# Cross attentions with packed outputs, denominators spread by transfers, maxima turned one step later, and a third row buffer in the last experts

### Which function is being tuned?

```python
cos, sin = _rope_cos_sin(max(Sq, Sk), D)
...
q = q * cq + _rotate_half(q) * sq_
k = k * ck + _rotate_half(k) * sk_
scores = jnp.einsum('bqhd,bkhd->bhqk', q, k) / jnp.sqrt(jnp.float32(D))
scores = jnp.where(mask == 0, jnp.float32(-1e+30), scores)
attn = jax.nn.softmax(scores, axis=-1)
ctx = jnp.einsum('bhqk,bkhd->bqhd', attn, v).reshape(B, Sq, E)
return ctx @ Wo + bo
...
topv, topi = jax.lax.top_k(gate_logits, K)
topv = topv / jnp.sum(topv, axis=-1, keepdims=True)
onehot = (topi[..., None] == jnp.arange(E)).astype(x.dtype)
w = jnp.einsum('nk,nke->ne', topv, onehot)
h = jax.nn.selu(jnp.einsum('nh,ehf->enf', xf, exp_wi) + exp_bi[:, None, :])
out_e = jnp.einsum('enf,efh->enh', h, exp_wo) + exp_bo[:, None, :]
```

### What was edited?

Four parts. (1) `sum` and `norm` leave TensorE and GpSimd: transfers bring the row of sums of each head as a 128 x 16 tile (`rc`) and the outputs of the four heads, packed without gaps, into `op`; VectorE takes the reciprocal; one transfer writes it to memory and one reads it back repeated over the 16 partitions of a head (`rs`); VectorE multiplies once for two groups. That is seven transfers for a group. (2) `out` and the bias then take two packed blocks in place of four wide ones. (3) `turn` comes after the first `max` of the next group, and `peak` has one small instruction less. (4) In the last experts there are three row buffers, rows are asked for three tiles ahead, and the first two tiles' first weights are asked for after the scatter, each behind its rows.

```diff
+NORM_STEPS = 5
+
+MOVES = 1 + HG + 2
...
-    def maxima(self, g, b, begin=0, end=2 * HG * QC + 2):
+    def maxima(self, g, b, begin=0, end=2 * HG * QC + 2, alone=False):
+
         for i in range(begin, min(end, 2 * HG * QC)):
             self.add("max", b=b, g=g, k=i)
+            if self.to_turn:
+                self.add("turn", **self.to_turn.pop())
             yield
         if end > 2 * HG * QC:
             self.add("peak", b=b, g=g)
             yield
-            self.add("turn", b=b, g=g)
+            if alone:
+                self.add("turn", b=b, g=g)
+            else:
+                self.to_turn.append(dict(b=b, g=g))
             yield
...
     def normalise(self, g, b):
-        self.add("sum", b=b, g=g)
+
+        for kind in ("sum", "rec", "spread"):
+            self.add(kind, b=b, g=g)
+            yield
         yield
-        self.add("norm", b=b, g=g)
+        if g % 2:
+            self.add("norm", b=b, g=g)
         yield
...
+        a.op, a.rs = a.ot[:, 0:DC, :], a.ot[:, DC:2 * DC, :]
+        a.bvr = a.z[:, 0:DC * P].rearrange("p (c n) -> p c n", c=DC)
...
+def head_sum_sp(kn, a, u):
+
+    sp, z_full, m_full, moved = kn.nc.sync, kn.sema("z_full"), kn.sema("m_full"), kn.sema("moved", DMA)
+    sp.wait_ge(z_full.sem, z_full.at(u.n + 1))
+    if u.n:
+        sp.wait_ge(moved.sem, moved.at(MOVES * u.n))
+    if u.b:
+        outs = [x for x in a.plan.units if x.kind == "out" and x.b == u.b - 1]
+        sp.wait_ge(m_full.sem, m_full.at(outs[-1].m + 1))
+    elif a.p and u.g == 0:
+
+        for f in range(a.p.RING):
+            kept = kn.sema(f"p_k{f}", DMA)
+            sp.wait_ge(kept.sem, kept.at(a.p.stores[f]))
+    sp.dma_start(a.rc[:], a.z[HD::P // HG, :]).then_inc(moved.sem, DMA)
+    for j in range(HG):
+        to, of = HG * HD * (u.g % 2) + HD * j, P // HG * j
+        sp.dma_start(a.op[to:to + HD, u.g // 2, :], a.z[of:of + HD, :]).then_inc(moved.sem, DMA)
+
+
+def head_spread_sp(kn, a, u):
+
+    sp, r_full, moved = kn.nc.sync, kn.sema("r_full"), kn.sema("moved", DMA)
+    sums = kn.dram["sums"]
+    sp.wait_ge(r_full.sem, r_full.at(u.n + 1))
+    sp.wait_ge(moved.sem, moved.at(MOVES * u.n + 1 + HG))
+    sp.dma_start(sums.rearrange("j (a c) -> (j a) c", a=P // HG), a.rc[:]).then_inc(moved.sem, DMA)
+    sp.wait_ge(moved.sem, moved.at(MOVES * u.n + 2 + HG))
+    lo = HG * HD * (u.g % 2)
+    sp.dma_start(a.rs[lo:lo + HG * HD, u.g // 2, :],
+                 sums.rearrange("j (a n) -> j a n", a=1).to_broadcast([HG, HD, T])).then_inc(moved.sem, DMA)
...
-        elif u.kind == "sum":
-            pool.wait_ge(m_free.sem, m_free.at(u.m + 1))
-            if u.n:
-                before = [x for x in plan.units if x.kind == "norm"][u.n - 1]
-                pool.wait_ge(m_full.sem, m_full.at(before.m + 1))
-            pool.tensor_tensor(
-                a.r[:].rearrange("p (k n) -> p k n", n=P // HG),
-                kn.cst["ones"][:, 0:1].to_broadcast([P, T]).rearrange("p (k n) -> p k n", n=P // HG),
-                a.rc[:].rearrange("p (k a) -> p k a", a=1).to_broadcast([P, HG * QC, P // HG]),
-                ALU.mult).then_inc(r_full.sem, 1)
...
             mxp, mx = a.mxp[:, u.g % 2, :, :], a.mx
             kn.settle(dve, "dve_own", dve.tensor_tensor(mx[:, 0, :], mxp[:, 0, :], mxp[:, 1, :], ALU.max))
-            kn.settle(dve, "dve_own", dve.tensor_scalar(mx[:, 0, :], mx[:, 0, :], -1.0, None, ALU.mult))
-            split3(kn, dve, "dve_own", cst["ones"][:, 0:HG * QC], mx[:, 1, :], mx[:, 0, :],
-                   [a.nm[:, k, :] for k in range(3)], False).then_inc(nm_full.sem, 1)
+            kn.settle(dve, "dve_own", dve.tensor_scalar(a.nm[:, 0, :], mx[:, 0, :], -1.0, None, ALU.mult))
+            kn.settle(dve, "dve_own", dve.scalar_tensor_tensor(mx[:, 1, :], mx[:, 0, :], -1.0, a.nm[:, 0, :], ALU.mult, ALU.subtract))
+            kn.settle(dve, "dve_own", dve.tensor_tensor(a.nm[:, 1, :], mx[:, 1, :], cst["ones"][:, 0:HG * QC], ALU.mult))
+            dve.tensor_tensor(a.nm[:, 2, :], mx[:, 1, :], a.nm[:, 1, :], ALU.subtract).then_inc(nm_full.sem, 1)
...
-        elif u.kind == "sum":
-            dve.wait_ge(m_full.sem, m_full.at(u.m + 1))
-            if u.n:
-                dve.wait_ge(r_full.sem, r_full.at(u.n))
-            dve.reciprocal(a.rc[:], a.m_slot[u.m % 2][:, 0:HG * QC]).then_inc(m_free.sem, 1)
+        elif u.kind == "rec":
+            dve.wait_ge(moved.sem, moved.at(MOVES * u.n + 1 + HG))
+            dve.reciprocal(a.rc[:], a.rc[:]).then_inc(r_full.sem, 1)
         elif u.kind == "norm":
-            dve.wait_ge(m_full.sem, m_full.at(u.m + 1))
-            if a.p and u.n == 0:
-
-                for f in range(a.p.RING):
-                    kept = kn.sema(f"p_k{f}", DMA)
-                    dve.wait_ge(kept.sem, kept.at(a.p.stores[f]))
-            if u.b:
-                dve.wait_ge(m_full.sem, m_full.at(outs[TT * u.b - 1].m + 1))
-            dve.tensor_tensor(a.ot[:, u.g, :], a.z[:], a.m_slot[u.m % 2][:, 0:T], ALU.mult).then_inc(m_free.sem, 1)
+            dve.wait_ge(moved.sem, moved.at(MOVES * 2 * (u.n + 1)))
+            dve.tensor_tensor(a.op[:, u.g // 2, :], a.op[:, u.g // 2, :], a.rs[:, u.g // 2, :], ALU.mult).then_inc(ot_full.sem, 1)
...
-        elif u.kind == "sum":
-            slot = take_m(u.m)
-            pe.wait_ge(z_full.sem, z_full.at(u.n + 1))
-            for c in range(QC):
-                m = pe.matmul(slot[:, HG * c:HG * c + HG], a.z[:, P * c:P * c + P], a.one_sum, start=True, stop=True)
-            m.then_inc(m_full.sem, 1)
-        elif u.kind == "norm":
-            slot = take_m(u.m)
-            pe.wait_ge(r_full.sem, r_full.at(u.n + 1))
-            for c in range(QC):
-                m = pe.matmul(slot[:, P * c:P * c + P], a.r[:, P * c:P * c + P], cst["ident"][:], start=True, stop=True)
-            m.then_inc(m_full.sem, 1)
         elif u.kind == "out":
             slot = take_m(u.m)
             if u.k == 0:
-                done = [x for x in plan.units if x.kind == "norm" and (x.b, x.g) == (u.b, NG - 1)][0]
-                pe.wait_ge(m_free.sem, m_free.at(done.m + 1))
-            for g in range(NG):
-                m = pe.matmul(slot[:, 0:D], a.ot[:, g, P * u.k:P * u.k + P], a.woa[:, g, :], start=g == 0, stop=g == NG - 1)
+                pe.wait_ge(ot_full.sem, ot_full.at(DC * (u.b + 1)))
+            for c in range(DC):
+                m = pe.matmul(slot[:, 0:D], a.op[:, c, P * u.k:P * u.k + P], a.wo[:, c, :], start=c == 0, stop=c == DC - 1)
             m.then_inc(m_full.sem, 1)
...
             act.wait_ge(pv_done.sem, pv_done.at(u.n + 1))
             if n:
-                act.wait_ge(m_free.sem, m_free.at(norms[n - 1].m + 1))
+                act.wait_ge(moved.sem, moved.at(MOVES * (n - 1) + 1 + HG))
             act.copy(a.z[:], a.pv[:]).then_inc(z_full.sem, 1)
...
-        a.xt, a.xtT = sb("xt", [P, 2, D + 1]), sb("xtT", [P, 2, DC, P])
+        a.xt, a.xtT = sb("xt", [P, 3, D + 1]), sb("xtT", [P, 2, DC, P])
...
     def rows(m):
         row = pool.value_load(a.tile_row[0:1, m:m + 1], min_val=0, max_val=GATED_ROWS - P)
-        if m >= 2:
-            pool.wait_ge(t_full.sem, t_full.at(m - 1))
-            pool.wait_ge(dest_made.sem, dest_made.at(m - 1))
-        pool.dma_start(a.xt[:, m % 2, :], kn.dram["xregion"][bass.ds(row, P), :]).then_inc(xl[m % 2].sem, DMA)
+        if m >= 3:
+            pool.wait_ge(t_full.sem, t_full.at(m - 2))
+            pool.wait_ge(dest_made.sem, dest_made.at(m - 2))
+        pool.dma_start(a.xt[:, m % 3, :], kn.dram["xregion"][bass.ds(row, P), :]).then_inc(xl[m % 3].sem, DMA)
 
     pool.wait_ge(routed.sem, routed.at(1))
-    for m in range(2):
-        weights(m)
     pool.wait_ge(scatter.sem, scatter.at(CHOICES * NT))
     for m in range(2):
         rows(m)
+        weights(m)
+    rows(2)
     def back_to(m):
         pool.wait_ge(dest_made.sem, dest_made.at(m + 1))
         pool.wait_ge(y_free.sem, y_free.at(NT + m + 1))
...
     for m in range(a.M):
         if m + 2 < a.M:
-            rows(m + 2)
             weights(m + 2)
+        if m + 3 < a.M:
+            rows(m + 3)
```

More of the change, by code:

```diff
@@ L469, in __init__ @@
         self.set_of = {}
-        self.units, self.count = [], {}
+        self.units, self.count, self.to_turn = [], {}, []
         self.lead = 8 if mask else 12
@@ L492, in add @@
             u.s = self.next("s")
-        elif kind in ("max", "turn", "sum", "norm", "out", "bias"):
+        elif kind in ("max", "turn", "out", "bias"):
             u.m = self.next("m")
-        if kind in ("pv", "turn", "sum", "norm", "take", "peak"):
+        if kind in ("pv", "turn", "sum", "rec", "spread", "norm", "take", "peak"):
             u.n = self.next(kind)
@@ L592, in lay_out @@
         v = self.project(0, (), "v")
-        for n, _ in enumerate(self.maxima(0, 0)):
+        for n, _ in enumerate(self.maxima(0, 0, alone=True)):
             if n % 2:
@@ L635, in lay_out_ready @@
         self.add("prep", k=0)
-        for _ in self.maxima(0, 0):
```

(49 more changed lines are left out.)

32 lines of the change are left out of this document (11 added, 21 removed).

### What does the profiler show before the change?

The page is one execution under the profiler, slowest core; times in us unless marked ns, Lnnn a source line. Parts: engine busy times, 40 slices in busy tenths (PEclk is TensorE's granted clock), DMA queues, the critical chain, the costliest instruction groups (busy, mean ns, idle before and its releaser), DMA issues.

```text
span 3969.3 us, 54222 instructions
## 1 busy us (share of the span) xinstructions
PE 3534.6 (89%) x19368; PEld 1902.5 (48%) x19368; DVE 2212.0 (56%) x3645; ACT 2053.0 (52%) x4490; POOL 704.4 (18%) x748
## 2 busy tenths in 40 slices
PE   5899999988689999998799799999997979987997
PEld 3334343335333333333588333333326856687886
DVE  6766666737667777773401477777743032264333
ACT  2566666653236666666333266667671322254554
POOL 2111111001234432000302131210002010022322
PEclk7999999999789999999799699999997989998998
DMA  8132323005654342100864654644207521042454
GB/s 190 49 85 65 85 65 84 18 26 187 171 173 98 103 93 66 34 18 5 262 222 160 183 150 101 173 102 101 60 1 256 182 91 66 1 139 97 174 172 163
DMA packets 291653, 443.55 MB, mean 112 GB/s; under 512 B 49803, under 2 KB 216915, under 8 KB 289211
## 3 DMA queue, kind: packets, MB, share of 16 engines
q1 hardware_dynamic: 220342, 279.80, 25.3%
q0 software_dynamic: 29568, 104.65, 7.6%
q10 hardware_dynamic: 41477, 55.63, 4.9%
HBM read 286.96 MB, written 153.52 MB: 111 GB/s over the span
## 4 chain that ended last, share of the span: by engine, by line
PE 66%; DVE 17%; issue 6%; DMA 4%; ACT 4%; POOL 2%; SPq 1%; ACTq 0%; POOLq 0%; DVEq 0%
PE pv L1295 14%; DVE mxp L1134 11%; PE m L1259 11%; PE s L1281 9%; PE h L2767 4%; PE h L2342 4%; PE y L2351 3%; PE y L2775 3%; PE m L1316 2%; PE y L1753 2%; PE s L1733 2%; PE s L1226 2%; PE m L1308 1%; PE s L1243 1%; PE m L1302 1%
## 5 line engine op out<-in xcount | busy, mean ns | idle before, releaser
L1134 DVE TENSOR_REDUCE mxp<-m 128x1 f32<-128x802 f32 x1536 | 1445.5, 987 | 490.7 <-PE m L1259 489.0
L1386 ACT ACTIVATE e_t<-s 128x512 f32<-128x512 f32 (+1 forms) x2496 | 1357.6, 598 | 623.4 <-PE s L1281 622.3
L1281 PE MATMUL s<-qaug,kaug 100*128 100x512 bf16 (+1 forms) x2496 | 861.4, 384 | 14.7 <-ACT e_t L1386 11.8
L1259 PE MATMUL m<-kaug,qaug 97*128 97x401 bf16 x3072 | 804.4, 344 | 63.6 <-DVE mxp L1134 21.5
L1295 PE MATMUL pv<-e_t,v 128*32 128x512 f32 (+1 forms) x4992 | 667.6, 607 | 0.2
L1281 PEld LDWEIGHTS s<-qaug,kaug 100*128 100x128 bf16 (+1 forms) x2496 | 235.1, 100 | 683.5 <-ACT e_t L1386 483.9
L1259 PEld LDWEIGHTS m<-kaug,qaug 97*128 97x128 bf16 x3072 | 273.8, 99 | 459.4 <-DVE mxp L1134 224.0
L1079 POOL TENSOR_TENSOR r<-ones,rc 128x512 f32<-128x512 f32 x48 | 50.0, 1041 | 1455.3 <-DVE rc L1158 1455.3
L2837 ACT ACTIVATE ez<-h,b 128x128 f32<-128x128 f32 x440 | 120.1, 388 | 172.8 <-PE h L2767 149.9
L1295 PEld LDWEIGHTS pv<-e_t,v 128*32 128x32 f32 (+1 forms) x4992 | 98.3, 108 | 216.0 <-ACT e_t L1386 149.2
L2229 DVE SCALAR_TENSOR_TENSOR y<-y,b 128x256 f32<-128x256 f32 x39 | 16.6, 425 | 308.9 <-PE y L2351 308.9
(11 more groups left out here) (376 smaller groups left out, 3891.1 us busy)
## 6 DMA issues: line engine op xcount, KB each, us to landing
w<-in_L_w POOLq DMA_DIRECT2D x78, 1024.0 KB
w<-in_L_w SPq DMA_DIRECT2D x24, 1024.0 KB
xregion<-zero ACTq DMA_DIRECT2D x10, 2056.0 KB, 11.9
kaug<-kparts SPq DMA_DIRECT2D x16, 1200.8 KB
kaug<-kready SPq DMA_DIRECT2D x32, 600.4 KB
kaug<-kready SPq DMA_DIRECT2D x16, 1200.8 KB
vn<-values SPq DMA_DIRECT2D x8, 1536.0 KB
values<-p_vb ACTq DMA_DIRECT2D x21, 512.0 KB
```

The costliest lines, as they stand in the source:

```text
L1134: dve.tensor_reduce(a.mxp[:, u.g % 2, half, n:n + 1], a.m_slot[u.m % 2][:].rearrange("p (a n) -> p a n", a=2)[:, :, 0:PIECE + 1], AX.XY, A ...
L1259: m = pe.matmul(slot[:, 512 * k:512 * k + PIECE + 1], a.qaug[0:R_MAX, u.g, j, P * qc:P * qc + P], a.kaug[0:R_MAX, u.g, j, k0:k0 + PIECE + ...
L1281: pe.matmul(slot[0:KW[u.k], :], a.kaug[0:R_ALL, u.g, u.j, P * u.k:P * u.k + KW[u.k]], a.qaug[0:R_ALL, u.g, u.j, :], start=True, stop=True) ...
L1386: act.activation(a.e_t[0:KW[u.k], e % 2, u.j, :], a.s_slot[u.s % 3][0:KW[u.k], :], ACT.Exp).then_inc(s_free.sem, 1)
```

### How long did it take before?

| what | value |
|---|---|
| median of three executions | 3974.27 us (3968.09 to 3975.69) |
| the profiled execution | 3970.46 us, its span 3969.3 us |
| busy over the span | PE 89%, DVE 56%, ACT 52%, POOL 18% |
| from 110 to 873 us (attention of layer 0) | PE 730.76 us busy of 763, DVE 499.79, ACT 511.84 |
| from 1090 to 1868 us (layer 1) | PE 723.22 us busy of 778, DVE 536.95, ACT 485.73 |
| from 1800 to 1850 us (its last groups) | PE 45.73 us busy of 50, DVE 19.07, ACT 38.00 |
| from 2215 to 2984 us (layer 2) | PE 719.47 us busy of 769, DVE 528.48, ACT 485.15 |
| from 3600 to 3969 us (experts of layer 3) | PE 310.74 us busy of 369 |
| PE idle before the first tile of these experts | 15.25 us |

### What happened to the run time?

New time over old: 0.9764, so faster.

| | before | after |
|---|---|---|
| median | 3971.18 us (3967.85 to 3975.69, 4 runs) | 3876.16 us (3873.91 to 3884.42, 4 runs) |
| ratio after to before | | 0.9764, 95% interval 0.9752 to 0.9776 |
| span of the profiled execution | 3969.3 us | 3876.7 us |
| PE busy over the span | 3534.6 us | 3409.0 us |

The kernel is 95 us faster. Where the 92.6 us between the two profiled spans lie is found by cutting both traces at the same instructions: the starts of the first `max` and the last `out` of each attention, and those of the first and the last up projection of the last experts.

What follows compares the result with a forecast made beforehand. The prediction took TensorE to bound the kernel where the change acts, busy 723.22 of 778 us in layer 1's attention. Its terms, 138 + 30 - 10 - 40 + 4 = 122 us gained, gave 3852 us, range 3812 to 3900.

Steps and rivals of the forecast that it cites:

- TensorE's work: Three attentions: both turnings of the sums go, the output projection halves; 150 us less, 12 buying nothing, so 138 gained.
- The maxima turned one step later: Attention: a `max` covers the small VectorE chain TensorE waits for, 44.9 us in 48 turns; 30 us gained.
- The ends of the attentions: From the sums' first turning to the output projection: about 8 us in place of 4.6; three ends cost 10 us.
- The shared queue and the other engines' pace: Attention: transfers share SP's queue with key loads, and VectorE and ScalarE release TensorE later; 40 us lost.
- The third row buffer: Last experts: removes at most waits after the first tile; of 21.6 us about 15 stay, so 4 us gained.
- The strongest way to the other side: Reciprocal behind key loads in SP's queue: VectorE held 4 us in each of 48 groups, 190 us lost, 4000 us total.

### Why was the prediction right in its direction and nearly in its size?

The main cause is TensorE's time. In the three attentions TensorE was busy for 95, 93 and 94% of the time before, and the change took 115.1 us of work from it: no products to turn the sums and turn their reciprocals back, and an output projection of two packed blocks in place of four wide ones. With that work put back as products that nobody waits for, and all else as after, the kernel took 113 us more, and was slower than before. The prediction, 3852 us in a range of 3812 to 3900, counted on this; 3876.16 us was measured, a gain of 95 us where 122 were forecast. That it came so near is in part luck: three terms were too good, by 25, 13 and 14 us, and two too bad, by 5 and 17. They were, one by one:

- TensorE's work, forecast 150 us less, of which 12 would buy nothing, so 138. This term was too large. Measured: 115.1 us less busy time, and 113 us more in the kernel's time with the work put back. The 150 were summed from the busy times of single lines, 45.9 + 54.6 + about 50. Lines overlap: the first product of a line begins while those of the line before still run, so the lines' busy times fell by 45.9 + 54.6 + 39.3 = 139.8 us and the engine's by 115.1 in the attentions. For the same reason half of the projection's products left 59.7 us of 99.0, and not half. The Trainium skill, "Perfetto Trace Analysis", section "Identifying the Most-Contended Engine", says that the busy share of matmuls is no good measure of how close a kernel is to its roofline, as pipelined instructions look smaller. No run here tests that; for the price of removed work the engine's busy time served, 115.1 us against 113.
- The maxima turned one step later, forecast 30 us. Measured: with this undone alone, the kernel took 17 us more (about 8 either way); TensorE's wait for VectorE's small chain went from 44.9 us before the change to 16.9, and back to 41.2 with it undone.
- The ends of the attentions, forecast 10 us lost. Measured: TensorE waits 33.4 us there in three attentions, where it waited 9.7, 24 us lost. Timed at the end of layer 1's attention, the chain takes 10.4 us, where 8 were assumed without a row for any transfer in it; the issue of its first five transfers, one after another, takes 3.1 us of that. And the products that it replaces had filled part of the old 4.6 us.
- The shared queue and the other engines' pace, forecast 40 us. Measured in TensorE's waits: 28 us more for VectorE's maxima (41.7 to 69.9), 7 us more for ScalarE's exponentials (11.8 to 18.4). The size was about right and the mechanism in part. The reciprocal waiting for the group's first five transfers held VectorE 2.5 us at most in mid-attention. What held it was the product waiting for the sums spread over the partitions, at three places, for 13.8, 12.6 and 9.5 us. TensorE stood 35.5 us behind these three, more than the 28 by which its waits for the maxima grew. The strongest way to the other side, 4 us in each of 48 groups, did not happen.
- The third row buffer, forecast 4 us. This was far too small. Measured: this part alone made the kernel before 21 us faster (14 to 28); its trace shows 14.7 us less in the stretch of 39 tiles and 1.8 ahead of it. Of the 14.7, 7.9 are busy time, most of it because a tile's products again begin under those of the tile before. The forecast took only the waits that the trace put down to row transfers, and took the first tile's 15.25 us for fixed; yet in the changed kernel TensorE's wait for that tile's rows fell to 9.5 us, as their transfer is now issued ahead of the first weights, followed by a new one of 4.3 us.

What is left of the gain: 21 + 113 + 17 = 151 us from the three parts as they were measured one at a time, and 95 in all, so some 56 us were given back. The waits that grew in the trace, 24 at the ends, 28 for the maxima and 7 for the exponentials, come to 59. Each of the three parts is uncertain by some 7 or 8 us, and parts need not add exactly, so the agreement is no proof.

The runs also show, for layer 1, what holds the product in mid-attention: the order of SP's issues. The write of the reciprocals stood behind SP's wait for a split of GpSimd from 1324.4 to 1343.87, and with the write and the read issued by ScalarE instead, the hold fell from 13.8 to 1.2 us. In layer 2 two causes lie together. Before the first hold the write was late too, by 12.6 us; before the second it was late by 4.0 us, but write and read took 5.6 and 10.4 us, where they take 1.4 and 3.4 at the quiet end of layer 1's attention. Issued by ScalarE, the write came early, and the holds were still 10.8 and 11.9 us: the reads took 14.6 and 15.6 us, with 2 MB of clearing issued just ahead of them in the same queue and the 16 DMA engines at a mean busy share of 0.94 or more. The Trainium skill, "DMA: Bandwidth & Descriptors", section "Issuing engines are not separate DMA queues", says that transfers of all issuing engines run on the same 16 DMA engines, and that issuing from several saves only the time of issue. Layer 2's holds fit that. Layer 1's shows that what an issuer waits for ahead of the transfer counts too. How much of the slow reads in layer 2 comes from the clearing ahead in the queue, and how much from the load on the DMA engines as a whole, is open.

Open is also how much time the holds cost. With more steps ahead of the product they shrank from 35.9 to 25.4 us in sum, and the kernel gained 17 us (about 8 either way). With ScalarE issuing as well, no product was held in mid-attention, but ScalarE's exponentials now waited up to 13.7 us for the write, and nothing was gained. In no run were both VectorE and ScalarE free of such holds.

### What carries over to other kernels?

Where one engine is busy for 95% of a stretch, its work is worth nearly its full time: here 113 us for 115. Size it by the engine's busy time over the stretch, not by a sum over lines. What replaces it must then cost that engine no new waits: the three attentions became only 73.7 us shorter. Work turned into transfers is cheap only while every step of the chain has slack: look at what stands ahead of each transfer in its issuer's order, at large transfers that run at the same time, and at the end of the stage, where nothing hides the chain. Handing a wait from one in-order engine to another can merely move it, as it did here from VectorE to ScalarE.

### What did the runs show that was not expected?

- A write of 8 KB landed 13 us after its issue ended, beside transfers of 2 MB and 1.5 MB; at the quiet end of layer 1's attention the same write took 1.4 us from its issue's start at 1826.32 to the read's issue at 1827.72.
- A third row buffer for tiles of 128 rows shortened a tile from 294.80 / 39 = 7.56 to 280.10 / 39 = 7.18 us, though the trace had shown only 6 us of waits for rows after the first tile in all 39. About half of the gain is busy time of TensorE, for the most part overlap between products that the short waits had cut off.
